# Three kinds of indirect scatters without a largest allowed index, in a four-layer graph network

### What does this kernel compute?

```python
h = jnp.maximum(_layernorm(x, axis=-1), 0.0)
x = x + gat(gat(h))            # two attention layers, 4 heads: softmax over the edges into each node
h = jnp.maximum(_layernorm(x, axis=-1), 0.0)
x = x + lanczos(h)             # 3 steps of w = segment_sum(edge_weight * v[src], ...), then 4 products
h = jnp.maximum(_layernorm(x, axis=-1), 0.0)
x = x + sage(h)                # 3 layers of segment_sum(h[src], dst) / degree, products, norm, prelu
h = jnp.maximum(_layernorm(x, axis=-1), 0.0)
m = relu(concat([h[src], edge_emb_W[edge_type]]) @ msg_W.T + msg_b)
agg = segment_sum(m, dst) / clip(degree, 1)
x = x + _layernorm(h + agg @ upd_W.T + upd_b) 
```

### What does the change do?

The three calls that scatter no longer pass `bounds_check`, the largest index that is let through. The gather passes none in either kernel. Everything else is as it was.

```diff
                     nc.gpsimd.indirect_dma_start(
                         out=edge_d, out_offset=bass.IndirectOffsetOnAxis(ap=idx[:, s, a:a + 1], axis=0),
-                        in_=pay[:, s, a, :], in_offset=None, bounds_check=NP * NP + JUNK - 1,
+                        in_=pay[:, s, a, :], in_offset=None,
                         compute_op=ALU.add).then_inc(S("border_added" if a == GB - 1 else "counts_added"), 16)
...
                     nc.gpsimd.indirect_dma_start(
                         out=rec_d, out_offset=bass.IndirectOffsetOnAxis(ap=place_slot[:, s, a:a + 1], axis=0),
-                        in_=rec_slot[:, s, a, :], in_offset=None, bounds_check=TP * NCH - 1).then_inc(S(f"records_sorted{s}"), 16)
+                        in_=rec_slot[:, s, a, :], in_offset=None).then_inc(S(f"records_sorted{s}"), 16)
...
                     nc.gpsimd.indirect_dma_start(
                         out=part_d, out_offset=bass.IndirectOffsetOnAxis(ap=place2_i[:, c:c + 1], axis=0),
-                        in_=rec[:, NA + c, :], in_offset=None, bounds_check=TP * RW2 - 1).then_inc(S(f"records_sorted{c % 2}"), 16)
+                        in_=rec[:, NA + c, :], in_offset=None).then_inc(S(f"records_sorted{c % 2}"), 16)
```

### What did one profiled run look like?

How to read it: one execution, slowest core, us unless ns; L and a number is a source line. 1 busy time by engine, 2 the same in 40 slices (tenths; PEclk the granted TensorE clock), 3 DMA queues, 4 the chain that set the end, 5 groups by cost and what they waited for, 6 DMA issues and landing times. The chain is left out here.

```text
span 5415.6 us, 73776 instructions
## 1 busy us (share of the span) xinstructions
PE 3348.7 (62%) x22777; PEld 2084.9 (38%) x22779; DVE 4044.7 (75%) x6650; ACT 1882.5 (35%) x2462; POOL 3920.5 (72%) x2525
## 2 busy tenths in 40 slices
PE   1322222222222566777633577769999999899999
PEld 1322222222220222222333322224444455699998
DVE  5798989898884998999899899981612101677776
ACT  1000000000001446999744699970001110433334
POOL 0388888888888888999888899985056650477775
PEclk6555555555556878999755799989999999999999
DMA  9622222222225994343699534347675677345454
GB/s 408 222 1 1 1 1 1 1 1 1 1 1 152 354 344 109 103 110 90 207 326 316 148 103 111 90 117 262 251 265 190 221 258 260 110 142 153 146 151 109
DMA packets 507289, 790.27 MB, mean 146 GB/s; under 512 B 294189, under 2 KB 389788, under 8 KB 469400
## 3 DMA queue, kind: packets, MB, share of 16 engines
q1 hardware_dynamic: 336886, 750.71, 41.8%
q0 software_dynamic: 164128, 35.36, 9.3%
q10 hardware_dynamic: 6146, 2.68, 0.2%
HBM read 603.67 MB, written 165.59 MB: 142 GB/s over the span
## 5 line engine op out<-in xcount | busy, mean ns | idle before, releaser
L732 POOL DMA_INDIRECT sorted_edges<-record_slot,place_slot x784 | 1638.2, 2090 | 275.6 <-issue 229.2
L711 POOL DMA_INDIRECT edge_weight_and_count<-weight_and_count,target x784 | 1234.5, 1575 | 447.9 <-issue 246.1
L826 PE MATMUL PS<-consts,key_slot 128*128 128x128 f32 x798 | 198.2, 427 | 1025.9 <-DVE target L1630 1022.3
L770 POOL DMA_INDIRECT feature_major<-message_table,copies_then_records x480 | 569.3, 1186 | 362.6 <-DMA message_table<-node_major 216.4
L782 PE MATMUL PS<-tiles,node_major 128*128 128x448 f32 (+1 forms) x2100 | 819.0, 548 | 9.7 <-ACT node_major L1273 9.7
L782 PE MATMUL PS<-tiles 128*64 128x392 f32 (+1 forms) x3200 | 628.2, 514 | 284.1 <-DVE tiles L1825 282.0
L1825 DVE SCALAR_TENSOR_TENSOR tiles<-tiles,copies_then_records 128x1568 f32<-128x1568 f32 (+1 forms) x400 | 699.0, 1784 | 12.8 <-ACT tiles L1390 11.9
L1767 DVE SCALAR_TENSOR_TENSOR feature_major<-tiles,s,feature_major 128x1600 f32<-128x1600 f32 (+3 forms) x384 | 679.1, 1846 | 19.4 <-ACT tiles L1337 19.1
L751 POOL DMA_INDIRECT paired_edges<-copies_then_records,edges x328 | 326.5, 995 | 350.0 <-issue 304.7
L826 PEld LDWEIGHTS PS<-consts,key_slot 128*128 128x128 f32 x798 | 154.8, 223 | 1048.1 <-DVE target L1630 1044.3
L782 PEld LDWEIGHTS PS<-tiles,node_major 128*128 128x128 f32 (+1 forms) x2100 | 400.3, 193 | 388.2 <-issue 373.7
(11 more groups left out here) (376 smaller groups left out, 4922.4 us busy)
## 6 DMA issues: line engine op xcount, KB each, us to landing
tiles<-edge_weight_turned SPq DMA_DIRECT2D x72, 1568.0 KB, 8.1
tiles<-edge_count SPq DMA_DIRECT2D x72, 1568.0 KB, 8.1
tiles<-edge_weight_and_count SPq DMA_DIRECT2D x48, 1600.0 KB, 9.6
edge_weight_and_count<-feature_major SPq DMA_DIRECT2D x48, 1568.0 KB, 39.4
copies_then_records<-edge_count SPq DMA_DIRECT2D x192, 392.0 KB
tiles<-edge_weight_and_count SPq DMA_DIRECT2D x48, 1536.0 KB
feature_major<-types_and_sources SPq DMA_DIRECT2D x119, 512.0 KB
edge_weight_turned<-feature_major SPq DMA_DIRECT2D x48, 768.0 KB, 11.1
```

What stands on the lines that cost most here:

```text
L711: nc.gpsimd.indirect_dma_start(out=edge_d, out_offset=bass.IndirectOffsetOnAxis(ap=idx[:, s, a:a + 1], axis=0), in_=pay[:, s, a, :], in_of ...
L732: nc.gpsimd.indirect_dma_start(out=rec_d, out_offset=bass.IndirectOffsetOnAxis(ap=place_slot[:, s, a:a + 1], axis=0), in_=rec_slot[:, s, a ...
L770: nc.gpsimd.indirect_dma_start(out=msg[i % GATHERED][:, a, :], out_offset=None, in_=table_d, in_offset=bass.IndirectOffsetOnAxis(ap=rec[:, ...
```

### How fast was the old version?

| | |
|---|---|
| Time, median of 3 runs | 5405.72 us (5404.14 to 5416.64) |
| The profiled execution: time, span | 5417.3 us, 5415.6 us |
| Busy share: TensorE, VectorE, ScalarE, GpSimd | 62%, 75%, 35%, 72% |
| Edge-matrix scatters (L711) | x784, 1234.5 us busy, mean 1575 ns |
| First-sort scatters (L732) | x784, 1638.2 us busy, mean 2090 ns |
| Second-sort scatters (L751) | x328, 326.5 us busy, mean 995 ns |
| Gathers (L770) | x480, 569.3 us busy, mean 1186 ns |

### What was predicted before the run?

GpSimd's queue was taken to set the time twice, in the edge-matrix stage and the first sort. Savings of 20 and 12 us, 32 us off 5405.7, gave about 5374 us, range 5330 to 5410.

### What happened to the run time?

The kernel needs nearly the same time, 0.33% less.

| | before | after |
|---|---|---|
| Median | 5426.61 us (5404.14 to 5458.5, 42 runs) | 5409.57 us (5399.11 to 5425.71, 42 runs) |
| Ratio | | 0.9967, 95% interval 0.9956 to 0.9977 |
| Profiled execution, span | 5415.6 us | 5414.4 us |

The ratio is 18 us of 5426.61 (0.0033 x 5426.61). The three first runs of the kernel before had a median of 5405.72 us; over 42 runs it is 5426.61 us, so the forecast's difference, 32 us, is compared with the 18 us of the ratio. That 5409.57 us lies just inside the forecast range of 5330 to 5410 us is luck: the range hung on a start that the first three runs had put 21 us too low. The two profiled executions differ by 1.2 us only, and the kernel before spreads over 54 us, the one after over 27 us. So what follows compares stages, not ends.

The account below looks back on a forecast made before the run.

Parts of the forecast that it names:

- The price of the limit: Per scatter, 0.026 us: plain scatter's best 0.977 us against the limit-free gather's 0.951 us, register move counted as hidden.
- The edge-matrix term: Edge-matrix stage: 784 scatters at 0.026 us each save 20 us, less than VectorE's 69.9 us of slack there.
- The first sort's term: First sort's scatters: at most another 20 us, taken as 12 us because they are stretched beside VectorE's attention work.
- The room: Load of the sorted records: VectorE stands 109.6 us for it, so the first sort's 12 us saving fits under that.
- The other side: Scatters without limit run at the gather's median, 1.008 us; 1568 cost 0.031 us more each, about 5454 us; slower 0.05.

### Why was the prediction wrong in its sizes and right in its direction?

The forecast was 32 us less, from two terms: 20 us in the edge-matrix stage and 12 us in the first sort. Measured were 18 us less (5426.61 to 5409.57 us in the medians, ratio 0.9967, interval 0.9956 to 0.9977).

**The cause of the gain** is the first sort alone. With the limit taken from the first sort only, the kernel had the whole gain (ratio 0.9962, 0.9943 to 0.998); with it taken from the other two kinds only, none (1.0001, 0.998 to 1.0021). The sort now ends some 67 us sooner (last scatter at 3692.2 us instead of 3759.5), ahead of the point where TensorE needs the marks made from the sorted records; TensorE's wait for them, 11.8, 8.9 and 24.0 us in the three undelayed profiles of kernels where the first sort kept its limit, fell to zero. Their mean of 14.9 us, with the 2.6 us of clock told below, gives an estimate of 17.5 us, about the 18 us of the ratio.

**The price of the limit was taken from the wrong control.** The gather without a limit takes 0.951 us at best and the plain scatter with one 0.977, and the forecast booked the whole 0.026 us as the limit. The scatter without a limit takes 0.963 us. The limit costs 0.014 us, and the other 0.012 us is what a gather is quicker by. The second sort's scatters, which run mostly undisturbed, agree at the median: 0.982 us with a limit, 0.969 without.

**The edge-matrix term, 20 us, was nearly nothing.** The price was carried over from the plain scatter to the adding one. That takes 1.561 us at the median with the limit and without; the stage from its first scatter to the start of its last went from 1479.4 to 1476.6 us, and even that is not the limit's: with the limit kept and only the register moves gone it took 1473.8 us. Taking the limit away from this scatter and the second sort's alone left the kernel's time unchanged (1.0001, 0.998 to 1.0021), which rules 20 us out. Why the adding scatter pays nothing was not tried. The forecast said that no row told the add from the limit in its 1.557 us, and should have given this term a wide range with zero in it.

**The first sort's term, 12 us, was reckoned as count times price.** It brought about 18 us, by another way. 784 x 0.014 us is 11 us; the sort's end moved by 67. In the attention many of GpSimd's instructions end only in a break of VectorE's period of 5.30 us, and how many fit into a period depends on where they fall in it. In the two attention stretches 348 scatters were issued instead of 298, and the 112 small copies between them took 98.1 us in all instead of 141.6. That this hangs on the 0.014 us inside the scatter and not on the 0.029 us register move is shown both ways: with the limit kept and the move gone the time stays (ratio 0.9995, scatter at best 0.978 us); with the move put back and no limit, it stays low (0.9939, 0.963 us). The way from 0.014 us to 67 us is the place within the period, as far as the traces tell: with a limit in the first sort, 30 of 46 first copies of a block started 0.941 to 0.962 us ahead of a pair of VectorE's long operations and took 2.8 to 5.0 us; without it, all 63 started 0.963 to 0.983 us ahead and took 0.20 to 0.22 us. No run moved the place alone.

On such contention the Trainium skill, page GPSIMD Engine Reference, section Specifications, says that GpSimd's SBUF interfaces are shared with VectorE, with contention when VectorE's instruction has two SBUF inputs or runs in a 2-port perf mode. The traces agree as far as they go: the scatter of 0.96 us often takes 4.99 us beside operations that combine two tensors in SBUF (L1818, L1825), while the adding scatter keeps its 1.561 us at the median beside comparisons that read one from PSUM (L1607).

**The room was read from the wrong engine.** The forecast took VectorE's 109.6 us of standing for the sorted records as the sum up to which an earlier sort pays. VectorE had nothing urgent behind it; TensorE did, but only after it had run the first Lanczos product, and its wait was 11.8 us. An earlier sort pays up to that wait, plus 2.6 us because the granted clock had dropped to 0.50, the level of 1.2 GHz, after TensorE had stood (of the 25 matmuls that work on the marks behind the wait, the first started 0.27 us apart instead of 0.14, which makes 19 x 0.13 us). From the end of the attention to the first Lanczos result this is 141.2 us before and 126.8 after, 14.4 us. It was tested with 40 us of unneeded fills on GpSimd added between sort and load: the kernel before became 50 us slower (5476.2 us), so had no room; the kernel after stayed at 5408.0 us, and the two lay 68 us apart, where 18 us count without the delay. The last scatters agree: they began at 3758.8 us in the mean of the four profiles with the limit in the first sort (3733.4 to 3775.8) and at 3699.4 us in that of the four without (3692.2 to 3714.3).

The kernel before spreads from 5404 to 5458 us, the kernel after from 5399 to 5426. It would follow if the kernel before pays for each late end of its sort, and the three undelayed profiles go that way (TensorE's waits of 8.9, 11.8 and 24.0 us with times of 5400.6, 5417.3 and 5430.8 us), but three profiles do not show it. Why the first three runs all fell at the low end stays open.

**The other side** of the forecast, scatters at 1.008 us and a slower kernel, did not come: no kind of scatter became slower at its best. Its 0.031 us had set the gather's median, 1.008 us, against the scatter's best, 0.977 us; best against best, the gather was the quicker one, 0.951 us.

**Open:** the last stage, from the first gather on, took between 746 and 764 us in eight profiles, whether or not the first sort had a limit. It took back 9.7 us in the pair of profiles of before and after. With an unused register move put ahead of each scatter of the first sort, and no limit, the kernel took 5391.6 us, 18 us less than without the moves, as much as the whole change gave; its last stage was the shortest, 746.4 us. The stage goes with GpSimd's busy time on its gathers (560.4 us there, 582.2 us in the kernel after, 569.3 us in the one before). What stretches the gathers was not tried, and one profile per kernel does not tell a property of the kernel from a draw.

### What carries over to other kernels?

Ask of a wait which engine is last: an engine that stands 110 us for a transfer may have only 12 us behind it that anybody needs, and what is worth having is read from the next engine's wait for its result. A small cut in instructions that run beside another engine's periodic work is not worth count times cut: here 14 ns for each of 784 scatters moved the end of GpSimd's queue by 67 us, and at another place in the period the same 14 ns might move it by little. Where a kernel's runs spread more than the gain forecast, a few runs do not give the base; here three gave 5406 us and 42 gave 5427.

### What did the runs show of the hardware?

A largest allowed index costs a plain scatter of 128 x 8 bytes 0.014 us of GpSimd (0.977 to 0.963 us at best, 0.982 to 0.969 us at the median of the second sort), and a scatter that adds, 1.561 us, nothing at the median. The 29 ns register move that loads the limit is hidden: the gap between two scatters is 0.30 us with it and without. A GpSimd copy of 128 x 14 words, 0.2 us undisturbed, took up to 6.2 us beside VectorE's two-tensor operations, and a scatter up to 6.7 us, in one profile 12.9 us. The edge is sharp: such a copy took 0.20 to 0.22 us when it started 0.963 to 0.983 us ahead of a pair of those operations, and 2.8 to 5.0 us when it started 0.941 to 0.962 us ahead.
